# Expert blocks over pairs packed without gaps, with register-addressed groups

### What is the reference?

```python
x = x + jnp.tanh(g_xattn[0]) * xattn(layernorm(x), ctx_512, Wq, Wkv, Wo)    # 16 heads of 8, 64 keys
x = x + jnp.tanh(g_ffn[0]) * ffn(layernorm(x), switch_w, switch_b, gate_w, up_w, down_w)

def ffn(x, ...):                                    # 1024 tokens of 128, E = 8 experts, F = 352, K = 2
    logits = xf @ switch_w.T + switch_b
    topw, sel = jax.lax.top_k(logits, K)
    topw = jax.nn.softmax(topw, axis=-1)
    we = jnp.sum(jax.nn.one_hot(sel, E) * topw[:, :, None], axis=1)
    h = silu(jnp.einsum('td,efd->tef', xf, gate_w)) * jnp.einsum('td,efd->tef', xf, up_w)
    out = jnp.einsum('tef,edf->ted', h, down_w)
    return jnp.einsum('ted,te->td', out, we)
```

### What does the change do?

The pairs are sorted by expert without padding, so they fill 16 groups of 128. An expert's pairs can start inside a group, so there are still 23 blocks, each a pair (group, expert): a block takes its whole group through its expert, and only the rows of that expert have a share and a row to be scattered to. The 16 groups are gathered and transposed once each into `xgT` in SBUF; a block's high and low parts are made from there, with the group's number in a register of ScalarE and of VectorE. All ranks come from one pass over both halves, and lane and start of a rank are cut out of the bits of a float that has 2^23 added. The experts and groups of the blocks and the shares' parts are worked out on GpSimd; TensorE loads the experts' numbers ahead of the product that gives the rows. GpSimd casts the weights of two experts, ScalarE the other six, and the last two experts' subtractions move ahead of the router. The filler counts change. The zero row of the padded pairs goes.

```diff
 EPS = 1e-5
 BG = 2
 BLOCK = 128
-GATHERED = 8
+WHOLE = 8388608.0
+LANDINGS = 8
 SCATTERED = 8
+FIRST_GATHERS = 8
 PT_LAG = 2
-WARM = (6, 16, 4)
+WARM = (6, 14, 12)
 PROB_SLOTS = 4
 WARM_UP = 16
 PT_BANKS = 3
+POOL_CASTS = 2
...
-    BLOCKS = PAIRS_ALL // BLOCK + E - 1
+    GROUPS = PAIRS_ALL // BLOCK
+    BLOCKS = GROUPS + E - 1
+    WHOLE_BITS = 75 << 24
...
-        xg = sb("xg", [P, GATHERED, D])
+        xg = sb("xg", [P, GROUPS, D])
+        xgT = sb("xgT", [D, GROUPS, BLOCK])
...
+            def cast_weights(e):
+                pool.wait_ge(w_loaded[e // PER_LOAD], 16)
+                pool.wait_ge(w_tail_loaded[e // PER_LOAD], 16)
+                pool.tensor_copy(w[:, e, 0], w_raw[:, e, 1]).then_inc(w_hi_cast, 1)
+            def lo_weights(e):
+                if e < POOL_CASTS:
+                    pool.wait_ge(w_hi_cast, e + 1)
+                else:
+                    pool.wait_ge(w_hi_ready, e - POOL_CASTS + 1)
+                pool.tensor_tensor(w[:, e, 1], w_raw[:, e, 1], f32(w[:, e, 0]), ALU.subtract).then_inc(w_lo_ready, 1)
...
-            for e in range(E - 2):
+            pool.tensor_copy(above_b[:], above[:]).then_inc(below_ready, 1)
+            for e in range(E):
+                if e < POOL_CASTS:
+                    cast_weights(e)
                 lo_weights(e)
...
+            for g in range(NG):
+                ln2_rstd(g)
+            def expert_starts(g):
+                pool.wait_ge(topi_ready, g + 1)
+                pool.tensor_scalar(expert_at[:, :, of_group(g)], top_i[:, of_group(g), 0:2].rearrange("p t k -> p k t"),
+                                   float(BLOCK), None, ALU.mult).then_inc(expert_at_ready, 1)
...
+            def experts_of_blocks():
+                pool.wait_ge(iotas_ready, 5)
+                pool.wait_ge(bases_ready, 1)
+                pool.wait_ge(limits_ready, 1)
+                pool.tensor_tensor(beyond[:], limits_f[:], bases[:].unsqueeze(1).to_broadcast([1, BLOCKS, E]), ALU.subtract).then_inc(beyond_ready, 1)
+                pool.wait_ge(beyond_ready, 1)
+                pool.tensor_scalar(passed[:], beyond[:], 0.0, 1.0, ALU.max, ALU.min).then_inc(passed_ready, 1)
+                pool.wait_ge(passed_ready, 1)
+                pool.tensor_tensor(passed_4[:], passed[:, :, 0:4], passed[:, :, 4:8], ALU.add).then_inc(passed_ready, 1)
+                pool.wait_ge(passed_ready, 2)
+                pool.tensor_tensor(passed_2[:], passed_4[:, :, 0:2], passed_4[:, :, 2:4], ALU.add).then_inc(passed_ready, 1)
+                pool.wait_ge(passed_ready, 3)
+                pool.tensor_tensor(experts_f[:], passed_2[:, :, 0], passed_2[:, :, 1], ALU.add).then_inc(experts_f_ready, 1)
+                pool.wait_ge(experts_f_ready, 1)
+                pool.tensor_scalar(experts_i[:], experts_f[:], -1.0, None, ALU.add).then_inc(experts_ready, 1)
+                pool.wait_ge(experts_ready, 1)
+                pool.tensor_tensor(groups_i[:], iota_b[0:1], experts_i[:], ALU.subtract).then_inc(groups_ready, 1)
...
+            def gather(g):
+                if g >= LANDINGS:
+                    pool.wait_ge(xgT_done, g - LANDINGS + 1)
+                pool.indirect_dma_start(xg[:, g], None, x2_rows, bass.IndirectOffsetOnAxis(rows[:, g:g + 1], 0)).then_inc(gathered[g % LANDINGS], 16)
             def scatter(b):
+                if b == 0:
+                    pool.wait_ge(block_rows_ready, 1)
                 pool.wait_ge(y_ready, b + 1)
-                pool.indirect_dma_start(y_rows, bass.IndirectOffsetOnAxis(rows[:, b:b + 1], 0), y[:, b % SCATTERED], None,
+                pool.indirect_dma_start(y_rows, bass.IndirectOffsetOnAxis(block_rows[:, b:b + 1], 0), y[:, b % SCATTERED], None,
                                         bounds_check=PAIRS_ALL - 1, oob_is_err=False).then_inc(scattered[b % SCATTERED], 16)
-            pool.wait_ge(pads_cleared, 1)
+            for g in range(NG):
+                expert_starts(g)
+            experts_of_blocks()
+            shares_in_parts()
             pool.wait_ge(x2_stored, 64)
-            pool.wait_ge(no_row_stored, 16)
             pool.wait_ge(rows_ready, 1)
-            for b in range(GATHERED):
-                gather(b)
+            for g in range(FIRST_GATHERS):
+                gather(g)
             for b in range(BLOCKS):
...
+                if b + FIRST_GATHERS < GROUPS:
+                    gather(b + FIRST_GATHERS)
                 scatter(b)
...
+            act.wait_ge(groups_ready, 1)
+            _, group = nc.values_load_multi_w_load_instructions(
+                groups_i[0:1, :], [mybir.EngineType.Activation], min_val=0, max_val=GROUPS - 1,
...
+            def xgT_copy(g):
+                act.wait_ge(xgT_done, g + 1)
+                act.copy(xgT[:, g], banks[:, XG_BANK + g % 2, 0:BLOCK]).then_inc(xgT_copied, 1)
             def xg_hi_part(b):
-                act.wait_ge(xgT_done, b + 1)
-                act.copy(xg_hi[:, b % 2], banks[:, XG_BANK + b % 2, 0:BLOCK]).then_inc(xg_hi_ready, 1)
+                act.wait_ge(xgT_copied, min(b, GROUPS - 1) + 1)
+                if b >= 2:
+                    act.wait_ge(up_done, b - 1)
+                act.copy(xg_hi[:, b % 2], xgT[:, bass.ds(group[b], 1)].rearrange("p g n -> p (g n)")).then_inc(xg_hi_ready, 1)
...
+            xgT_copy(0)
             xg_hi_part(0)
+            xgT_copy(1)
             xg_hi_part(1)
+            xgT_copy(2)
             for at in range(BLOCKS + 1):
                 if at < BLOCKS:
                     swish(at)
+                if at + 3 < GROUPS:
+                    xgT_copy(at + 3)
                 if at >= 1:
...
-                dve.tensor_tensor_scan(upto[:, g].rearrange("p e t -> p (e t)"), restart[:].rearrange("p e t -> p (e t)"),
-                                       chosen[:, g].rearrange("p e t -> p (e t)"), 0.0, ALU.mult, ALU.add).then_inc(upto_ready, 1)
+                dve.tensor_tensor_scan(upto[:, g].rearrange("p e t -> p (e t)"), chosen[:, g].rearrange("p e t -> p (e t)"),
+                                       nothing[:], WHOLE - 1.0, ALU.add, ALU.add).then_inc(upto_ready, 1)
                 dve.wait_ge(upto_ready, g + 1)
...
+                dve.tensor_scalar(reached[:, g, 1:], upto[:, g, :, GT - 1], 1.0 - WHOLE, None, ALU.add).then_inc(reached_ready, 1)
+            def lanes():
+                dve.wait_ge(rank_done, 1)
+                dve.tensor_tensor(rank_e[:], upto[:].rearrange("p g e t -> p g t e"),
+                                  banks[:, RANK_BANK, 0:NG * E].rearrange("p (g e) -> p g e", e=E).unsqueeze(2).to_broadcast([P, NG, GT, E]),
+                                  ALU.add).then_inc(rank_e_ready, 1)
+                dve.tensor_scalar(bases[:], banks[0:1, RANK_BANK, NG * E:(NG + 1) * E], float(PAIRS_ALL - 1), None, ALU.min).then_inc(bases_ready, 1)
+                dve.wait_ge(rank_e_ready, 1)
+                dve.tensor_tensor(rank_k[:], is_top[:], rank_e[:].rearrange("p g t e -> p (g t) e").unsqueeze(1).to_broadcast([P, 2, NT, E]),
                                   ALU.mult).then_inc(rank_k_ready, 1)
...
+                dve.wait_ge(rank_k_ready, 1)
+                dve.tensor_reduce(rank[:], rank_k[:], AX.X, ALU.add).then_inc(rank_ready, 1)
+                dve.wait_ge(rank_ready, 1)
+                dve.tensor_scalar(lane[:], rank[:].bitcast(I32), BLOCK - 1, WHOLE_BITS, ALU.bitwise_and, ALU.bitwise_or).then_inc(lane_ready, 1)
+                dve.tensor_scalar(start[:], rank[:].bitcast(I32), PAIRS_ALL - BLOCK, WHOLE_BITS, ALU.bitwise_and, ALU.bitwise_or).then_inc(start_ready, 1)
+                dve.wait_ge(lanes_ready, 1)
+                dve.wait_ge(lane_ready, 1)
+                lane_w = lane[:].bitcast(F32)
                 for k in range(2):
-                    for t in range(g * GT, (g + 1) * GT):
-                        ins = dve.tensor_scalar(in_lane[:, k, t], lanes_b[:], lane_f[:, k, t:t + 1], None, ALU.is_equal)
+                    for t in range(NT):
+                        ins = dve.tensor_scalar(in_lane[:, k, t], lanes_w[:], lane_w[:, k, t:t + 1], None, ALU.is_equal)
                 ins.then_inc(in_lane_ready, 1)
...
+            def rows_of_groups():
+                dve.wait_ge(iotas_ready, 5)
+                dve.wait_ge(starts_ready, 1)
+                dve.wait_ge(start_ready, 1)
+                dve.tensor_tensor(in_group[:], start[:].bitcast(F32).rearrange("p k t -> p (k t)").unsqueeze(2).to_broadcast([P, KJ, GROUPS]),
+                                  starts_w[:, 0:GROUPS].unsqueeze(1).to_broadcast([P, KJ, GROUPS]), ALU.is_equal).then_inc(in_group_ready, 1)
+                dve.wait_ge(in_group_ready, 1)
+                dve.tensor_tensor(rows_of[:], in_group[:], pair_row[:].unsqueeze(2).to_broadcast([P, KJ, GROUPS]),
                                   ALU.mult).then_inc(rows_of_ready, 1)
...
+            def rows_and_shares_of_blocks():
+                dve.wait_ge(expert_at_ready, NG)
```

(184 more changed lines are left out.)

139 lines of the change are left out of this document (33 added, 106 removed).

### Where does the old version spend its time?

How to read it: one execution, slowest core, us unless ns; L and a number is a source line. 1 busy time by engine, 2 the same in 40 slices (tenths; PEclk the granted TensorE clock), 3 DMA queues, 4 the chain that set the end, 5 groups by cost and what they waited for, 6 DMA issues and landing times.

```text
span 133.8 us, 2447 instructions
## 1 busy us (share of the span) xinstructions
PE 102.3 (76%) x745; PEld 83.5 (62%) x745; DVE 100.1 (75%) x291; ACT 62.7 (47%) x127; POOL 80.2 (60%) x95
## 2 busy tenths in 40 slices
PE   4986996989796349971389999999999999962000
PEld 5733434547474238551359899999999999952000
DVE  6779999999697997999522688788787887761063
ACT  3132798989898425000013555555655556520000
POOL 7299828686839820000687777877878777786000
PEclk9999999999999955599555999999999999999655
DMA  3899940000000040500022221211221131110294
GB/s 112 205 350 350 357 158 7 0 0 0 5 0 2 25 132 0 157 2 0 25 61 50 48 59 44 54 46 39 51 38 44 44 46 49 39 42 15 78 275 118
DMA packets 10878, 10.46 MB, mean 78 GB/s; under 512 B 1902, under 2 KB 9203, under 8 KB 10866
## 3 DMA queue, kind: packets, MB, share of 16 engines
q1 hardware_dynamic: 8146, 7.09, 17.1%
q0 software_dynamic: 1472, 2.56, 7.9%
q10 hardware_dynamic: 1248, 0.66, 1.7%
HBM read 7.68 MB, written 3.08 MB: 80 GB/s over the span
## 4 chain that ended last, share of the span: by engine, by line
PE 42%; DVE 20%; ACT 12%; POOL 9%; issue 8%; DMA 7%; ACTq 1%; POOLq 0%; DVEq 0%
ACT probsT L439 6%; PE banks L928 6%; POOL y_rows L392 5%; PE banks L1063 5%; PE banks L1065 5%; PE banks L1064 5%; PE banks L1072 5%; PE banks L1084 4%; PE banks L1086 3%; DMA y_pairs<-y_rows 3%; PE banks L854 3%; DMA xg<-x_rows,rows 3%; PE banks L1048 2%; DVE in_lane L683 2%; ACT w L446 2%
## 5 line engine op out<-in xcount | busy, mean ns | idle before, releaser
L388 POOL DMA_INDIRECT xg<-x_rows,rows x23 | 22.3, 972 | 20.4 <-DVE rows L728 13.7
L392 POOL DMA_INDIRECT y_rows<-y,rows x23 | 23.0, 1000 | 7.6 <-issue 6.0
L346 POOL TENSOR_TENSOR w<-w_raw,w 128x1088 fp32r<-128x1088 f32 (+1 forms) x10 | 20.2, 2036 | 6.8 <-ACT w L446 6.8
L813 DVE SCALAR_TENSOR_TENSOR h<-silu,share,banks 128x352 f32<-128x352 f32 x23 | 13.3, 580 | 7.5 <-ACT silu L500 4.5
L1063 PE MATMUL banks<-w,xg_hi 128*128 x46 | 17.6, 382 | 0.2 <-DVE xg_lo L808 0.2
L818 DVE TENSOR_TENSOR h_lo<-banks,h_hi 128x384 fp32r<-128x384 f32 x23 | 12.8, 558 | 5.3 <-ACT h_hi L504 5.3
L496 ACT CAST xg_hi<-banks 128x128 fp32r<-128x128 f32 x23 | 6.1, 265 | 22.3 <-PE banks L1048 22.3
L1065 PE MATMUL banks<-w,xg_lo 128*128 x46 | 15.7, 340 | 0.0
L504 ACT CAST h_hi<-banks 128x384 fp32r<-128x384 f32 x23 | 11.0, 479 | 9.7 <-PE banks L1072 9.7
L1064 PE MATMUL banks<-w,xg_hi 128*128 x46 | 15.5, 338 | 0.0
L1084 PE MATMUL banks<-w,h_hi 128*128 x69 | 14.0, 311 | 0.6 <-DVE y L825 0.6
(11 more groups left out here) (149 smaller groups left out, 218.3 us busy)
## 6 DMA issues: line engine op xcount, KB each, us to landing
w_raw<-experts_w SPq DMA_DIRECT2D x4, 960.0 KB, 8.6
x_rows<-xn SPq DMA_DIRECT2D x4, 256.0 KB, 2.6
y_pairs<-y_rows SPq DMA_DIRECT2D x4, 128.0 KB, 3.2
y_pairs<-y_rows ACTq DMA_DIRECT2D x4, 128.0 KB, 3.7
out<-x SPq DMA_DIRECT2D x4, 128.0 KB, 1.8
w_raw<-experts_tail SPq DMA_DIRECT2D x4, 96.0 KB, 8.7
xg<-x_rows,rows POOLq DMA_INDIRECT x23, 2.6
y_rows<-y,rows POOLq DMA_INDIRECT x23, 2.3
```

Source lines behind the costliest of these rows:

```text
L346: ins = pool.tensor_tensor(w[:, e, 1, some], w_raw[:, e, 1, some], f32(w[:, e, 0, some]), ALU.subtract)
L388: pool.indirect_dma_start(xg[:, b % GATHERED], None, x2_rows, bass.IndirectOffsetOnAxis(rows[:, b:b + 1], 0)).then_inc(gathered[b % GATHER ...
L392: pool.indirect_dma_start(y_rows, bass.IndirectOffsetOnAxis(rows[:, b:b + 1], 0), y[:, b % SCATTERED], None, bounds_check=PAIRS_ALL - 1, o ...
L813: dve.scalar_tensor_tensor(h[:, b % 2, 0:FF], silu[:, b % 2], share[:, b:b + 1], banks[:, GU_BANK + 2 * (b % 2) + 1, 0:FF], ALU.mult, ALU. ...
```

### What were the times without the change?

| what | value |
|---|---|
| median of three runs | 137.84 us |
| the profiled execution, its own time | 135.66 us |
| span of its trace | 133.8 us |
| TensorE busy | 102.3 us (76%) |
| VectorE busy | 100.1 us (75%) |
| GpSimd busy | 80.2 us (60%) |
| ScalarE busy | 62.7 us (47%) |
| gathers | 23, 972 ns each on GpSimd |
| scatters | 23, 1000 ns each on GpSimd |
| mean granted clock of TensorE | 0.89 |

### Faster or slower?

Change in run time: +7.8%.

The changed kernel took 146.80 us (median) against 137.81 us for the kernel before, 9.0 us or 6.5% more; the ratio, which compares the fast executions of each kernel alone (135.87 us was the fastest of the kernel before, the others took 137.78 to 137.95 us), is 1.078 with a 95% interval of 1.0724 to 1.0836. The span of its profiled execution is 144.9 us, where it was 133.8 us.

What follows compares the result with a forecast made beforehand. Four limits in succession: VectorE's router beside GpSimd, VectorE's rank chain, the start of the blocks, TensorE-bound blocks. Gains 2.6 + 1.0 + 0.5 + 0.6 + 0.4 = 5.1 us gave 132.7 us, between 129.3 and 136.3.

Steps and rivals of the forecast that it cites:

- slower: Outcome for the whole kernel's time, given 0.06, against 0.92 for faster by over 0.2% and 0.02 for within 0.2%.
- strongest rival: Before the blocks: half-clock fillers behind late expert numbers, row numbers some 4 us later, blocks cold; about 138.5 us.
- Blocks: The 23 blocks: count unchanged, TensorE-bound, not shortened by packing; added ScalarE copies fit into its waits for TensorE.
- Ranks to row numbers: VectorE's rank chain: 8.3 us to 5.8 us, less 1.5 us charged for TensorE's wait, loads and fillers; 1.0 us gained.
- Start of the blocks: Ahead of the blocks: extra copy and third gather cost about 1 us, twelve fillers return about 1.5 us; net 0.5 us.
- Router: Second half's routing: GpSimd's subtractions moved away give about 2.1 us, perhaps 0.5 us more by TensorE's clock.
- Seven transposes of gathered rows less: In the blocks: without a transpose between, product transposes start 1.99 us apart instead of 2.07 us; worth 0.6 us.
- Scatters no longer trail the sums: End of the blocks: GpSimd issues seven gathers fewer, so its scatters keep up with the sums; 0.4 us gained.

### Why was the prediction wrong?

It forecast 5.1 us off (132.7 us), with "slower" at 0.06; the kernel took 146.80 us, also beyond the 138.5 us of its strongest rival. In the traces 8.2 us were lost in the blocks, 4.4 us between the ranks and the row numbers and 1.3 us around them, and 2.8 us were won ahead of them. The main cause is the order of two ScalarE instructions in every block: swapping them alone made the blocks 7.7 us shorter and the time 140.79 us. Step by step:

- **Blocks: the added copies were to fit into ScalarE's waits for TensorE, and the blocks to stay bound by TensorE.** This is the step that failed most. The copies fit by their 0.27 us. Their place doesn't: ScalarE took its instructions in program order, and the copy of a gathered group's transpose, which TensorE makes last in its turn, stands ahead of `h_hi`, the eviction of h's transposes that TensorE made earlier. `h_hi` came 1.1 us after the transposes had ended, and `h_lo` (VectorE's low part) and the next transposes of h, which need the same PSUM bank, came after it. So the starts of these transposes were mostly 2.79 us apart instead of 2.07 us: 33.18 us from the first to the thirteenth, against 24.57 us. With nothing changed but the two ScalarE instructions swapped, the period was 2.07 us and the blocks 7.7 us shorter (53.49 us instead of 61.15 us). With ScalarE's order kept and TensorE's transpose of the group moved ahead of those of h it was mostly 2.1 us. Busy shares couldn't show this; the two engines' program orders, laid side by side for one turn, would have. The Trainium skill, page "PSUM — Partial Sum Buffer", section "Engine vs sequencer instructions", calls the queues of ScalarE, VectorE and GpSimd strictly first in, first out; by that rule an instruction that could run waits behind one that can't, and the trace agrees (1.58 us of idle ScalarE before one copy, with the input of `h_hi` there for the last 0.95 us of it).
- **Ranks to row numbers: 1.5 us were charged for TensorE's wait, register loads and fillers, leaving a gain of 1.0 us.** It cost 4.4 us: 12.8 us where it had been 8.4 us. The estimate of VectorE's part (5.8 us) was right. The term that failed is the 1.5 us charged for TensorE: a load that can't start before the experts' numbers, 2.4 us until the next instruction with the register loads in them, and 14 fillers at 0.42 us (5.90 us) stand in one order before the product, 7.0 us behind VectorE's part with the product itself. The row of the kernel before from which 0.35 us for a filler was read shows ten of sixteen; all sixteen took 4.83 us, 0.30 us each, and hid behind VectorE's work, which the fourteen couldn't. With the ScalarE order swapped, leaving out the 14 fillers as well brought the row numbers to 7.3 us after the rank product and the time down by another 6.6 us, to 134.23 us, 2.7% below the kernel before.
- **Start of the blocks: twelve fillers behind the row product were to raise the clock earlier and return 1.5 us.** They didn't. From 64 to 68 us, during these fillers, the granted clock was 1.00 (2.4 GHz); then TensorE was busy for 1.25 us of the next four, waiting for the gathers, and from 72 to 76 us, in the first blocks, it was 0.50 (1.2 GHz). The stretch from row numbers to first gate product grew by 0.6 us, where a net gain of 0.5 us was forecast. The first gate product stands behind the transpose of the third gathered group and started at 71.93 us, though its own operands were there at 71.00 us; and the first gather took 1.91 us on GpSimd where it had taken 1.23 us, for a reason that no run isolates.
- **Router: 2.1 us back by moving GpSimd's subtractions, perhaps 0.5 us more by the clock.** Right in both parts: the second half's rank product came 2.84 us earlier. The 128x32 operation fell from 1.19 to 0.19 us and the add behind it from 1.25 to 0.19 us once GpSimd's subtractions no longer ran beside them, and the first half's top two were worked out 2.35 us earlier. The granted clock from 42 to 52 us was 1.00 where it had been 0.72, and the transposes of x took 0.66 instead of 1.11 us. No run changes one of the two alone. The Trainium skill, page "SBUF — State Buffer", section "SBUF: two separate sides", says that a VectorE operation with two SBUF inputs and a GpSimd operation that reads SBUF take one port pair in turns, each for a whole instruction; the stretched operation has two SBUF inputs, and the trace agrees.
- **Seven transposes of gathered rows less, 0.6 us.** Right in kind: eight of the last ten periods between the transposes of h are 1.99 to 2.00 us, where they had been 2.07 to 2.08 us, and the ten together are 0.43 us shorter.
- **Scatters no longer trail the sums, 0.4 us at the end.** Nothing: the last scatter started 0.78 us after the end of its sum, where it had been 0.77 us. The scatter before it also started 0.78 us after its sum in both kernels: in the kernel before, GpSimd had caught up before the end, so there was nothing to win.
- **The strongest way to the other side: row numbers some 4 us late and cold blocks, 138.5 us.** It had the fillers before the row product and the low clock of the first blocks right and lacked the ScalarE order, so it stopped 8 us short.

The last 0.7 us of the difference, behind the last scatter, was seen in one execution of each kernel and is left unexplained.

### What carries over to other kernels?

When a copy or an eviction is added to an in-order engine, its place matters more than its length: write down the order in which the producer makes its outputs in one turn, and let the consumer take them in that order. Before trusting "it fits into the idle time", ask what that idle time waits for, and what stands behind it in the queue. Fillers belong where the engine waits for others, behind work that others wait for; and after a faster loop, look again at the engine that feeds it, since its lead may have been enough only for the slower one (here nine gathers ahead, 2.60 us for a gather and a scatter, and blocks of 2.07 us: one block waited 1.7 us).

### What did the runs show of the hardware?

- Fewer fillers left TensorE's clock higher where it mattered. With 14 and 12 fillers the clock was up (1.00, 2.4 GHz) before the blocks, fell over the wait for the gathers, and the first blocks ran at about 0.5 (1.2 GHz). With the 14 left out, the remaining twelve ran at half clock from 60.7 us and reached further towards the first gather; the clock rose just ahead of the blocks and was 1.00 from 68 us on. From the first gate product to the first transposes of h it took 1.7 us less. The trace with eleven gathers ahead and the same twelve fillers agrees (clock 1.00 from 68 us on, first gate product at 70.54 us).
- Two traces part in their first 10 us though their instructions up to there are the same. After sixteen warm-up transposes (3.68 and 3.67 us) the products of the values took 1.09 us in the changed kernel and 1.97 us in the one with ScalarE's order swapped, and at the rank product the second was 1.7 us behind:

```profile
6.35 1.09 PE L906 MATMUL banks<-wkv,ctxT_sb 64*64 64x128 f32 x16
```

```profile
7.04 1.97 PE L906 MATMUL banks<-wkv,ctxT_sb 64*64 64x128 f32 x16
```

The granted clock reads 1.00 over this stretch in both, so the cause stays open. The times of the kernel before lie at 135.6 to 136.2 us and at 137.4 to 138.8 us; that this is the same difference is likely by its size, and not shown.
